# Linear attention with a rail feed-forward: when the second block's x is asked for, and the order of some results

## The edit

- The SyncE queue asked for block 1's x when block 0's x had landed; now it asks when the first LayerNorm result of block 0 has been written.
- GpSimd, which issues the loads of the weights, now waits for block 1's first x tile before it asks for the second half of K's weights; all its later loads stand behind that.
- In block 8 the key sums of block 7 move ahead of the third and fourth K products, in the bank order, on TensorE and on VectorE; `norm_q`, `spread_q`, `om_q` come half a V projection or so later against `tx` and V.
- In blocks 9 to 14 VectorE does the second LayerNorm result, the mask and the copy of the turned context ahead of the residual.
- In blocks 0 and 1, K's last products and some V evictions change places.

```diff
 f_order(b), b == NC
-        return ([("NK", b, 0)] + [("MK", b, u) for u in range(4)] + [("KS", a, 0), ("NQ", b, 0),
-                ("BQ", b, 0), ("BQ", b, 1), ("MQ", b, 0), ("MQ", b, 1)])
+        return ([("NK", b, 0), ("MK", b, 0), ("MK", b, 1), ("KS", a, 0), ("MK", b, 2),
+                ("MK", b, 3), ("NQ", b, 0), ("BQ", b, 0), ("BQ", b, 1), ("MQ", b, 0), ("MQ", b, 1)])
 tensor_program, blocks 0 and 1
             proj_v(0, 0, 1)
+            proj_v(0, 1, 0)
             norm_k(1, 1, (1,))
-            proj_v(0, 1, 0)
+            proj_v(0, 1, 1)
             om_k(1, 2)
-            proj_v(0, 1, 1)
+            proj_v(1, 0, 0)
             om_k(1, 3)
-            proj_v(1, 0, 0)
             proj_v(1, 0, 1)
 tensor_program, block 8
             state(a, 1)
+            key_sums(a, 0, (0, 1))
             proj_q(b, 2, 1)
             om_k(b, 2)
             proj_q(b, 3, 0)
             proj_q(b, 3, 1)
             om_k(b, 3)
             proj_v(b, 0, 0)
-            key_sums(a, 0, (0, 1))
             proj_v(b, 0, 1)
+            proj_v(b, 1, 0)
             norm_q(b)
-            proj_v(b, 1, 0)
             proj_v(b, 1, 1)
-            spread_q(b, 0)
             tx(b + 1, 0)
             proj_v(b, 2, 0)
+            spread_q(b, 0)
+            proj_v(b, 2, 1)
             spread_q(b, 1)
-            proj_v(b, 2, 1)
-            om_q(b, 0)
             tx(b + 1, 1)
             proj_v(b, 3, 0)
+            om_q(b, 0)
+            proj_v(b, 3, 1)
             om_q(b, 1)
-            proj_v(b, 3, 1)
 vector_program, block 8
             zn_k(b, 1)
+            key_sums(a, 0, NC)
             ln1_apply(b + 1, 0)
             ln1_apply(b + 1, 1)
             feat_k(b, 0)
             zn_k(b, 2)
             zn_k(b, 3)
-            key_sums(a, 0, NC)
             norm_q(b)
+            tx(b + 1, 0)
             zn_q(b, 0)
-            tx(b + 1, 0)
 vector_program, blocks 9 to 14
                 key_sums(a, 0, ks + 1)
+                ln1_apply(b + 1, 1)
+                mask(a, 1, 1)
+                tc(a, 0)
                 if k >= 0:
                     out_resid(k)
-                mask(a, 1, 1)
-                ln1_apply(b + 1, 1)
-                tc(a, 0)
 scalar_program, blocks 0 and 1
             inv_k(1, 1, (1,))
+            evict_v(0, 1)
             ln1_rstd(2)
-            evict_v(0, 1)
+            evict_v(1, 0)
             feat_k(1, 1)
-            evict_v(1, 0)
 sync_program
-            for tt in range(2):
-                s.wait_ge(S["dxl%d" % tt], 16)
+            s.wait_ge(S["v_lnx"], 1)
             for tt in range(2):
                 s.dma_start(xt[tt][:, :], tok(x_carry, 2 + tt)).then_inc(S["dxa%d" % tt], 16)
 gpsimd_program
             for j in range(2):
+                if j:
+                    g.wait_ge(S["dxa0"], 16)
                 g.dma_start(AP(wk_bf, j * 512, [[DB * 1024, 128], [1024, 8], [1, 512]]),
```

## What the kernel has to compute

```python
def step(carry, inp):                       # causal linear attention on features of q and k
    kv_cum = jnp.cumsum(kv_prod, axis=2) + kv_s[:, :, None]
    k_cum = jnp.cumsum(kc, axis=2) + k_s[:, :, None]
    ctx = jnp.einsum('bhtf,bhtfd->bhtd', qc, kv_cum)
    den = jnp.maximum(jnp.einsum('bhtf,bhtf->bht', qc, k_cum), 1e-06)
    return ((kv_cum[:, :, -1], k_cum[:, :, -1]), ctx / den[..., None])
...
x = x + _layernorm(_L0_attn_ref(_layernorm(x), ...))   # features: (zn @ omega)**2 * exp(...), zn = z / |z|
x = x + _layernorm(_L0_ffn_ref(_layernorm(x), ...))    # rails, gelu, then h @ w_cproj.T
```

## The kernel as it stood

| what | value |
|---|---|
| time, median of 3 runs | 1507.45 us (1507.35 to 1508.64) |
| the profiled execution | 1507.09 us, span 1505.5 us on the slowest core, 1499.9 to 1505.5 over the cores |
| TensorE busy | 1427.2 us, 95% of the span |
| VectorE, ScalarE busy | 757.3 us, 684.0 us |
| TensorE busy in 0 to 60 us | 35.11 us |
| TensorE busy in 60 to 560 us | 468.39 us |
| TensorE busy in 560 to 1505 us | 923.66 us |
| chain that ended last | TensorE 76%, VectorE 5%, issue 5%, ScalarE 5%, DMA 3% |
| DMA engines, busy share in 0 to 45 us and in 60 to 560 us | about all of them; 0.33 |

### Profiler output for the unedited kernel

How to read it: one execution, slowest core, us unless ns; L and a number is a source line. 1 busy time by engine, 2 the same in 40 slices (tenths; PEclk the granted TensorE clock), 3 DMA queues, 4 the chain that set the end, 5 groups by cost and what they waited for, 6 DMA issues and landing times.

```text
span 1505.5 us, 26769 instructions; the slowest of 8 cores (1499.9 to 1505.5 us)
## 1 busy us (share of the span) xinstructions
PE 1427.2 (95%) x9723; PEld 750.4 (50%) x9864; DVE 757.3 (50%) x1173; ACT 684.0 (45%) x1059; POOL 63.2 (4%) x103
## 2 busy tenths in 40 slices
PE   4899989999999889999999999999999999999997
PEld 4577766666667434444444444444444444444443
DVE  5466547888776767533333333333333333333676
ACT  3677767777777545422222222222222222222446
POOL 2000000000000011000000000000000000000000
PEclk9999999999999999999999999999999999999999
DMA  9921102332224755333303303113023033032244
GB/s 175 186 71 57 58 29 79 106 106 90 77 83 97 131 181 196 126 57 56 57 0 57 51 6 56 30 28 56 11 46 57 1 56 57 0 57 47 87 147 168
DMA packets 46575, 114.25 MB, mean 76 GB/s; under 512 B 4177, under 2 KB 8401, under 8 KB 46417
## 3 DMA queue, kind: packets, MB, share of 16 engines
q0 software_dynamic: 31440, 69.51, 24.0%
q1 hardware_dynamic: 15010, 43.02, 8.5%
HBM read 129.59 MB, written 26.21 MB: 103 GB/s over the span
## 4 chain that ended last, share of the span: by engine, by line
PE 76%; DVE 5%; issue 5%; ACT 5%; DVEq 4%; DMA 3%; ACTq 1%; POOL 0%; POOLq 0%
PE psB L975 54%; PE psP L420 7%; PE psP L462 4%; PE psP L601 3%; PE psZ L950 3%; DMA xt<-x_own 1%; DVEq L1014 1%; PE psPt L392 1%; DMA wk_bf<-wqkvT 1%; ACT eK L1585 1%; DMA wc<-wcT 1%; ACT sK L1586 1%; DVE pk L1070 1%; DVEq L1134 1%; ACTq L1567 1%
## 5 line engine op out<-in xcount | busy, mean ns | idle before, releaser
L975 PE MATMUL psB<-wc,h 128*128 128x512 bf16 x4003 | 900.1, 379 | 10.4 <-issue 2.9
L975 PEld LDWEIGHTS psB<-wc,h 128*128 128x128 bf16 x4096 | 389.5, 98 | 484.6 <-issue 34.7
L1478 DVE TENSOR_TENSOR oacc<-oacc,psB 128x1024 f32<-128x1024 f32 x236 | 288.1, 1221 | 530.1 <-PE psB L975 530.1
L1664 ACT ACTIVATE h<-psZ 128x1024 bf16<-128x1024 f32 x127 | 129.9, 1023 | 598.1 <-PE psZ L950 598.0
L420 PE MATMUL psP<-xT,wk_bf 128*128 128x256 bf16 x1024 | 126.6, 276 | 9.2 <-DMA wk_bf<-wqkvT 7.0
L462 PE MATMUL psP<-wv_bf,xT 128*128 128x512 bf16 x488 | 126.9, 384 | 5.3 <-ACT va L1603 2.4
L1666 ACT ACTIVATE h<-psZ 128x1024 bf16<-128x1024 f32 x127 | 129.3, 1018 | 0.0
L420 PEld LDWEIGHTS psP<-xT,wk_bf 128*128 128x128 bf16 x1024 | 99.1, 99 | 25.6 <-issue 10.6
L601 PE MATMUL psP<-wout_bf,ctxT 128*128 128x512 bf16 x239 | 63.9, 388 | 7.0 <-DVE ctxT L1050 2.5
L1522 ACT ACTIVATE zK<-psP,bqkv_sb 128x256 bf16<-128x256 f32 x128 | 52.9, 470 | 32.0 <-PE psP L420 31.4
L462 PEld LDWEIGHTS psP<-wv_bf,xT 128*128 128x128 bf16 x512 | 45.9, 99 | 43.2 <-issue 6.2
(11 more groups left out here) (160 smaller groups left out, 1104.9 us busy)
## 6 DMA issues: line engine op xcount, KB each, us to landing
wc<-wcT POOLq DMA_DIRECT2D x32, 1024.0 KB, 13.7
xl<-x_own SPq DMA_DIRECT2D x16, 512.0 KB, 4.3
ao_dr<-ao SPq DMA_DIRECT2D x32, 256.0 KB, 2.2
ai<-ao_dr POOLq DMA_DIRECT2D x16, 512.0 KB, 5.9
xt<-x_own POOLq DMA_DIRECT2D x16, 512.0 KB, 5.1
x_dr<-xt POOLq DMA_DIRECT2D x16, 512.0 KB, 3.3
y_out<-oacc SPq DMA_DIRECT2D x15, 512.0 KB, 3.8
xl<-x_carry SPq DMA_DIRECT2D x14, 512.0 KB, 5.1
```

What stands on the lines that cost most here:

```text
L975: m = t.matmul(psB[:, c:c + 512], hb[st % 3][:, cc * 512 + tt * 128:cc * 512 + tt * 128 + 128], wcb[grp % 2][:, cc * 1024 + oh * 512:cc * ...
L1478: v.tensor_tensor(acc, acc, part, op=ALU.add).then_inc(S["v_oa"], 1)
L1664: a.activation(hb[st % 3][:, b * 2048:b * 2048 + 1024], ps[:, 0:1024], AF.Gelu)
```

## Timing with the edit

About level: a run takes 0.24% less time than it did.

| | time, median | runs | beside the kernel before, on the same chip | ratio, 95% interval |
|---|---|---|---|---|
| changed kernel | 1505.15 us | 14 | 1508.53 us | 0.9976 (0.9967 to 0.9985) |

The kernel is faster by 0.24%, 3.6 us, with 0.15% to 0.33% in the interval. The time is that of the slowest core, and another core can be the slowest in each run, so every core has to be looked at: the profiled run took 1504.94 us, and its cores span 1493.8 to 1503.1 us.

What follows compares the result with a forecast made beforehand. TensorE's queue, with little slack, was taken as the bound, at the start held by transfers and first LayerNorms. Gains of 3.0, 2.3 and 2.7 us sum to 8.0, less 1.5: 6.5 us off 1507.45, so 1501.0 us, range 1497.0 to 1506.5.

Steps and rivals of the forecast that it cites:

- the start: Block 0 to block 1's turn: K's weights land 3 to 4 us earlier, x about as now; 3.0 us gained.
- the sum: Whole kernel: gains at the start, block 8 and the later blocks, 8.0 us together before 1.5 us is taken off.
- The strongest way to a slower time: Start: x keeps its request-to-use delay, block 1's turn slips to about 28 us; about 1510 us; slower 0.10.
- Block 8: TensorE's 2.31 us wait before the key sums: placed two K products earlier, they find a free bank; 2.3 us gained.
- The LayerNorm results of blocks 9 to 14: TensorE's five waits behind VectorE's residual and mask, 3.7 us together: turning the order round gains 2.7 us.
- 1.5 us off the whole sum for such waits: Whole kernel: 1.5 us of the 8.0 us taken off for waits reappearing behind ScalarE and VectorE.

## Afterwards

### Why the prediction was right in direction and wrong in size

Forecast were 1501.0 us, 6.5 us less than before; measured were 1505.15 us, and 3.6 us less by the ratio. The direction was right and the range held the time, but about half the gain was missing. The main cause of the measured outcome: new orders in blocks 0, 1 and 8 took 4.8 us out of TensorE's queue (174.7 us in the mean from block 1's norm product to block 9's K before, 169.95 after), and the start, which was to bring most, gave 1.5 us of that back. That the time still fell into the range is luck in part: 2.2 of the 4.8 us came from a place that the sum did not hold, and 1.0 us from a clock that it did not price.

- **The start, forecast as 3.0 us gained, lost 1.5 us.** The forecast was that block 1's x, asked for 3 us later, would let K's first weights land 3 to 4 us earlier and would itself "land about when it does now", since "nothing but its own megabyte is then ahead of it". The first half was right: the weights came 3.0 us earlier (16.73 us against 19.72, means over the cores). The second half is the step that failed. Asked for 3.3 us later (at 11.0 us), the second tile of block 1 was taken up by VectorE 2.1 us later (21.55 us against 19.41). Its way from request to landing was shorter, 9.7 us against 11.2, but by less than the delay, and K's first half was still coming in until 16.7 us. TensorE got its weights early, ran through block 0's K and then stood 2.4 us in the mean for block 1's LayerNorm result, where before it had not waited; block 1's first K product began at the same time as before (27.43 against 27.42 us). The loss came behind that, in a cost that the forecast had put at nothing: after 2.2 to 4.1 us of idle time five of the eight cores ran at a granted clock of 0.50, eight K products took 1.86 us in place of 1.03, and from block 0's norm product to block 1's it was 6.6 to 7.7 us in place of 5.8. The Trainium skill ("TensorE: Matmul & The Clock Gate", Part 1) says that "the default state is throttled, and activity releases the throttle"; the rows agree, with 0.51 after the wait and 1.00 again from 36 us on core 6. With this change of the start alone the kernel took 1510.26 us against 1507.74 (ratio 1.0014, interval 1.0004 to 1.0024); with the rest of the change and the old start it took 1502.85 us. With the early request put back and the second half of K's weights still held it took 1502.57 us and block 1's norm product came at 34.1 us in the mean in place of 35.5, so it is the late request that costs. The strongest way to a slower time that was named, that x keeps its delay from request to use, is what came about in part: 10.5 us from request to use after, 11.7 us before.
- **Block 8, where the key sums moved ahead of two K products, forecast as 2.3 us, brought 2.6 us.** The wait at the key sums did not vanish but fell from 2.31 to 0.87 us, so the bank was not quite free, and every core gained 1.6 us. The rest was not priced: on five cores the clock had fallen behind that wait (0.61 in the window behind it on core 0), which had cost 1.6 us more there, and it stays at 1.00 now. The place and the cause of the wait were right; that the size came out near 2.3 us is luck in part. With block 8's new order alone the kernel went from 1508.13 to 1504.83 us (ratio 0.9969, interval 0.9946 to 0.9992).
- **The LayerNorm results of blocks 9 to 14, put ahead of the residual on VectorE, forecast as 2.7 us, brought nothing.** TensorE's wait for them, 3.7 us in five times, is gone, and 4.7 us in six times stand behind ScalarE's eviction of a Q product instead: in ScalarE's queue the third Q eviction stands behind a copy of the turned x and a square, so the product after the turn finds its bank taken. With VectorE's old order the stretch of these blocks took 336.42 us in the mean, with the new one 336.99. The forecast took 1.5 us off the whole sum for such waits; here it was the whole term.
- **Blocks 0 and 1, not in the sum, brought 2.2 us.** The moved K and V products cut two waits of TensorE, 1.7 to 0.9 us and 2.4 to 1.7 us. On four cores the old wait had also been followed by a stretch at half clock: 145.5 us in place of 143.8 to block 8. This part was not run alone; with it the stretch is 142.1 to 142.6 us on every core of every kernel that was profiled, and without it 143.7 us or more, with the old start and with the new.
- **One core's rows for a time of eight.** The rows of before came from one core. The starts now spread over 32.8 to 38.5 us, where before they lay within 32.8 to 35.0, and the time follows the slowest core of each run.

Added up by these means the change is worth 3.3 us (1.5 lost; 2.6, 0 and 2.2 gained), which agrees with the 3.6 us of the ratio.

### What to carry to other kernels

Where two loads share the engines and one consumer needs both, serving one sooner buys nothing unless the other keeps its time: an early start followed by a wait can be worse than a late start that runs through, since TensorE's clock may halve behind the wait. A wait of 2 us or more in TensorE's queue can cost more than its length for the same reason (1.6 to 1.7 us more here, on some of the cores), and a reorder that removes it is worth reading at the granted clock as well. Before a wait is counted as a gain, the next condition of the same and of the following instruction has to be read, here the bank that another engine freed 0.1 us after the awaited result had come.

### What the runs showed of the hardware

- Idle times of TensorE of like length had different ends. Before the change all eight cores waited 2.40 us for the same V eviction; on four of them the granted clock then fell to 0.50 to 0.54 in windows of 2 us and the stretch to block 8 was 1.7 us longer, and on the other four it stayed at 1.00. In the changed kernel a wait of 1.93 us left the clock up on core 4 and one of 2.17 us did not on core 3; with the start alone changed, eight K products took 1.03 us behind a wait of 2.08 us (core 6), and with VectorE's old order in blocks 9 to 14 they took 1.86 us behind one of 2.06 us (core 3).
- While K's weights stream in, two x tiles of 512 KB each land 8.7 and 11.4 us after their request (core 0, before), where two tiles asked for at 1.07 us were in use by 4.85 and 7.33 us. The Trainium skill ("DMA: Bandwidth & Descriptors", Queues, rings and completion order) says that each engine goes round the queues that have work, a packet at a time; the rows agree in so far as the second x tile, asked for late, landed about 1.4 us sooner after its request when the second half of K's weights and all later loads were held back (9.7 against 11.1 us). Asked for early, it did not: 11.7 us with the hold and 11.3 us without. No run shows the turns of single packets.
